# Adding weighted expert rows into a table of x1 rows with accumulating indirect transfers, in place of a combining last stage

## The diff under test

The attention stage stores each tile of `x1` rows twice, to `x1_rows` and to a second table `sum_rows`. The routing stage no longer keeps the way back. It writes a table `token_weights` of 16384 x 8 values to device memory instead (one row of 32 bytes per token: its weight for each expert), sends empty places to spare rows behind the table, and zeroes those rows. In the experts' stage SP loads the weights of the experts. POOL issues, per pair, eight gathers of rows for the next pair, eight accumulating indirect transfers that add the result rows of this pair into `sum_rows`, and eight gathers of the 32-byte weight rows; then it waits for the accumulating transfers to land. DVE multiplies each result tile by its weight column (four instructions per block, after the bias) and may overwrite the result tiles only when POOL has seen the transfers of the pair before land (`y_free`). The last stage, now `finish`, loads 1 MB of `sum_rows` per turn in 16 turns with four buffers, takes the statistics of one turn while ACT works on the reciprocal root, normalises the turn before it and stores it.

```diff
...
-        x1d = nc.dram_tensor("x1_rows", [N, D], F32, kind="Internal").ap()
-        yd = nc.dram_tensor("expert_rows", [E * CAP, D], F32, kind="Internal").ap()
+        x1d = nc.dram_tensor("x1_rows", [N + 2 * SPB * P, D], F32, kind="Internal").ap()
+        acc = nc.dram_tensor("sum_rows", [N + 2 * SPB * P, D], F32, kind="Internal").ap()
+        wd = nc.dram_tensor("token_weights", [N + 2 * SPB * P, E], F32, kind="Internal").ap()
-                  vnorm, ramp, out_W, out_b, wg, x1d, keep, ident, ones, banks)
-        idx = ctx.enter_context(nc.sbuf_tensor("slot_token", [P, BLKS], U32))
-        slot = ctx.enter_context(nc.sbuf_tensor("token_slot", [P, TILES, TOPK], U32))
-        wk = ctx.enter_context(nc.sbuf_tensor("token_weight", [P, TOPK, TILES], F32))
-        route(nc, keep, ident, ones, banks, idx, slot, wk)
-        experts(nc, x1d, yd, w1, b1, w2, b2, idx, ident, banks)
-        combine(nc, x1d, yd, slot, wk, out.rearrange("b t d -> (b t) d"))
+                  vnorm, ramp, out_W, out_b, wg, x1d[0:N, :], acc[0:N, :], keep, ident, ones, banks)
+        idx = ctx.enter_context(nc.sbuf_tensor("slot_token", [P, BLKS + 2 * SPB], U32))
+        route(nc, keep, ident, ones, banks, idx, x1d, wd)
+        experts(nc, x1d, acc, wd, w1, b1, w2, b2, idx, ident, banks)
+        finish(nc, acc, out.rearrange("b t d -> (b t) d"))
...
                     yield
                     sp.wait_ge(x1_ready.sem, x1_ready.of(u))
-                    sp.dma_start(x1d.rearrange("(b t) d -> t b d", b=B)[bass.ds(s * P, P), bass.ds(grp * BPU, BPU), :],
-                                 y1).then_inc(x1_stored.sem, 16)
+                    for rows_of in (x1d, acc):
+                        sp.dma_start(rows_of.rearrange("(b t) d -> t b d", b=B)[bass.ds(s * P, P), bass.ds(grp * BPU, BPU), :],
+                                     y1).then_inc(x1_stored.sem, 16)
                     yield
                 rows(xin[:, :, :], 0, 0, x_loaded)
...
         with nc.Block() as block:
+            @block.sync
+            def _(sp):
+                sp.wait_ge(weighed, 1)
+                sp.dma_start(x1d[N:, :].rearrange("(k p) d -> p k d", p=P), zero[:, 0:D].unsqueeze(1).broadcast_to([P, 2 * SPB, D])).then_inc(wd_stored, 16)
+                sp.dma_start(wd[N:, :].rearrange("(k p) e -> p k e", p=P), zero[:, 0:E].unsqueeze(1).broadcast_to([P, 2 * SPB, E])).then_inc(wd_stored, 16)
+                sp.wait_ge(weighed, 2)
+                sp.dma_start(wd[0:N, :].rearrange("(t p) e -> p t e", p=P), weights[:, :, :], allow_slow_non_contiguous=True).then_inc(wd_stored, 16)
+                sp.wait_ge(wd_stored, 48)
+
             @block.gpsimd
             def _(pool):
...
                     st.then(V.tensor_tensor(m[:, 6, :], own[:, k, :], kept[:, k, :], ALU.mult))
-                    V.tensor_copy(slot[:, :, k], m[:, 6, :])
                     st.then(V.tensor_copy(ints[:, 0, k * TILES:(k + 1) * TILES], m[:, 6, :]))
                     st.then(V.tensor_tensor(m[:, 7, :], m[:, 1 + k, :], m[:, 4, :], ALU.mult))
-                    st.then(V.tensor_tensor(wk[:, k, :], m[:, 7, :], kept[:, k, :], ALU.mult))
+                    st.then(V.tensor_tensor(m[:, 7, :], m[:, 7, :], kept[:, k, :], ALU.mult))
+                    if k == 0:
+                        st.then(V.tensor_tensor(weights[:, :, :], oh[:, k, :, :], bc(m[:, 7, :]), ALU.mult))
+                    else:
+                        st.then(V.tensor_tensor(cand[:, :, :], oh[:, k, :, :], bc(m[:, 7, :]), ALU.mult))
+                        V.tensor_tensor(weights[:, :, :], weights[:, :, :], cand[:, :, :], ALU.add).then_inc(weighed, 1)
...
                 dve.wait_ge(cums, 9)
-                V.tensor_copy(idx[:, :], banks[0][:, 0:BLKS])
+
+                st.then(V.scalar_tensor_tensor(none[:, :], banks[0][:, 0:BLKS], 0.0, spare[:, :], ALU.is_equal, ALU.mult))
+                V.tensor_copy(idx[:, BLKS:], zero[:, 0:2 * SPB])
+                V.scalar_tensor_tensor(idx[:, 0:BLKS], banks[0][:, 0:BLKS], -1.0, none[:, :], ALU.add, ALU.add)
                 st.per = st.k
 
...
                 sp.dma_start(b1r[:, :], b1.rearrange("e (m p) -> (e m) p", p=P)).then_inc(b_loaded, 16)
-
-                def body(e, par, pair, n, j):
-                    sp.wait_ge(y_ready, n * 2 + 2)
-                    sp.dma_start(yd.rearrange("(n i p) d -> p n i d", i=SPB, p=P)[:, bass.ds(n, 1), :, :],
-                                 ysb[:, j:j + 1, :, :]).then_inc(y_stored[j], 16)
-                loop(sp, body)
-                for j in range(2):
-                    sp.wait_ge(y_stored[j], 16 * (E * BPE // 2 + 1))
+                for e in range(E):
+                    par = e % 2
+                    sp.wait_ge(expert_done, e + 1)
+                    sp.dma_start(w1s[:, par, :, :], w1[e, :, :].rearrange("(k p) n -> p k n", p=P)).then_inc(w_loaded[par], 16)
+                    sp.dma_start(w2s[:, par, :, :], w2[e, :, :].rearrange("(k p) n -> p k n", p=P)).then_inc(w_loaded[par], 16)
+                    if e > 1:
+                        sp.wait_ge(y_ready, (e - 1) * BPE)
+                    sp.dma_start(b2s[:, par, :], b2[e:e + 1, :].broadcast_to([P, D])).then_inc(w_loaded[par], 16)
+                for par in range(2):
+                    sp.wait_ge(w_loaded[par], E // 2 * 48)
 
             @block.gpsimd
             def _(pool):
-                def begin(e, par):
-                    pool.wait_ge(expert_done, e + 1)
-                    pool.dma_start(w1s[:, par:par + 1, :, :], w1[bass.ds(e, 1), :, :].rearrange("e (k p) n -> p e k n", p=P)).then_inc(w_loaded, 16)
-                    pool.dma_start(w2s[:, par:par + 1, :, :], w2[bass.ds(e, 1), :, :].rearrange("e (k p) n -> p e k n", p=P)).then_inc(w_loaded, 16)
-                    pool.dma_start(b2s[:, par, :], b2[bass.ds(e, 1), :].broadcast_to([P, D])).then_inc(w_loaded, 16)
-
-                def body(e, par, pair, n, j):
+                def gather(n, j):
                     pool.wait_ge(xg_used, n + 1)
                     pool.sem_inc(passed, 1)
                     pool.tensor_copy(icur[:, j, :], idx[:, bass.ds(n * SPB, SPB)]).then_inc(idx_ready, 1)
                     for i in range(SPB):
                         nc.gpsimd.indirect_dma_start(out=xg[:, j, i, :], out_offset=None, in_=x1d[:, :],
                                                      in_offset=bass.IndirectOffsetOnAxis(ap=icur[:, j, i:i + 1], axis=0)).then_inc(gathered[j], 16)
-                loop(pool, body, begin)
+                def scatter(pair, n, j):
+                    pool.wait_ge(y_ready, n + 1)
+                    pool.sem_inc(passed, 1)
+                    pool.tensor_copy(iout[:, j, :], idx[:, bass.ds(n * SPB, SPB)]).then_inc(iout_ready, 1)
+                    pool.wait_ge(iout_ready, n + 1)
+                    pool.sem_inc(passed, 1)
+                    for i in range(SPB):
+                        nc.gpsimd.indirect_dma_start(out=acc[:, :], out_offset=bass.IndirectOffsetOnAxis(ap=iout[:, j, i:i + 1], axis=0),
+                                                     in_=ysb[:, j, i, :], in_offset=None, compute_op=ALU.add).then_inc(y_stored[j], 16)
+                def weigh(j):
+                    for i in range(SPB):
+                        nc.gpsimd.indirect_dma_start(out=wr[:, j, i, :], out_offset=None, in_=wd[:, :],
+                                                     in_offset=bass.IndirectOffsetOnAxis(ap=icur[:, j, i:i + 1], axis=0)).then_inc(weights_in[j], 16)
+                for j in range(2):
+                    gather(j, j)
+                    weigh(j)
+                with pool.Fori(0, pairs) as pair:
+                    for j in range(2):
+                        pool.wait_ge(weights_in[j], pair * PAIR + PAIR)
+                        pool.sem_inc(passed, 1)
+                        gather(pair * 2 + (j + 2), j)
+                    for j in range(2):
+                        scatter(pair, pair * 2 + j, j)
+                    for j in range(2):
+                        weigh(j)
+                    for j in range(2):
+                        pool.wait_ge(y_stored[j], pair * PAIR + PAIR)
+                        pool.sem_inc(passed, 1)
+                    pool.sem_inc(y_free, 1)
+                for j in range(2):
+                    pool.wait_ge(y_stored[j], PAIR * pairs)
+                    pool.wait_ge(gathered[j], PAIR * (pairs + 1))
+                    pool.wait_ge(weights_in[j], PAIR * (pairs + 1))
 
             @block.vector
             def _(dve):
                 V = nc.vector
                 dve.sem_inc(xg_used, 2)
                 for j in range(2):
-                    dve.sem_inc(y_stored[j], 16)
+                    dve.sem_inc(y_free, 1)
                 dve.sem_inc(ring.freed["dve"], ring.count["dve"])
 
...
-                    dve.wait_ge(y_stored[j], pair * 16 + 16)
+                    dve.wait_ge(y_free, pair + 2)
                     for t in range(SPB // 2):
```

(47 more changed lines are left out.)

107 lines of the change are left out of this document (29 added, 78 removed).

## What the kernel has to compute

```
scores = softmax(x1 @ wg)                      # 8 experts
top-2 experts per token, weights g0, g1 normalised to sum 1
each expert takes at most CAP = 4096 tokens, in token order, first choices first
y[e] = gelu(rows_of_expert_e @ w1[e] + b1[e]) @ w2[e] + b2[e]
out  = layernorm(x1 + g0*kept0*y(first choice) + g1*kept1*y(second choice))
```

## The kernel as it stood

| | us |
|---|---|
| median of three runs | 5939.71 |
| the three runs | 5938.71, 5939.71, 5969.02 |
| the profiled execution, its own time | 5967.04 |
| span of its profile | 5965.4 |
| PE busy in the span | 5158.8 |
| DVE busy | 2928.0 |
| ACT busy | 1756.1 |
| POOL busy | 538.5 |

### Profiler output for the unedited kernel

One profiled execution on the slowest core, in us unless ns is written; L12 is line 12 of the kernel. 1 busy time (PEld: TensorE's weight loads), 2 busy tenths in 40 slices (PEclk: granted clock), 3 DMA queues, 4 the chain that ended last, 5 costly groups with the idle time before them and its releaser, 6 DMA issues. The chain is left out here.

```text
span 5965.4 us, 218898 instructions
## 1 busy us (share of the span) xinstructions
PE 5158.8 (86%) x98967; PEld 3328.7 (56%) x98967; DVE 2928.0 (49%) x6701; ACT 1756.1 (29%) x2887; POOL 538.5 (9%) x657
## 2 busy tenths in 40 slices
PE   5999999999999999999999658999999999999400
PEld 3555565656656565656565535666666666666300
DVE  6667676767667676767676384000000001000255
ACT  3333333333333343434333101212212211211122
POOL 0000000000000000000000001111111111111376
PEclk9899899999999999999998679999999999999755
DMA  1000000000000000000000001111111111111365
GB/s 30 18 15 22 19 18 22 19 22 15 22 19 20 21 18 22 18 22 19 22 19 18 14 4 40 50 33 50 49 35 47 36 49 50 35 50 35 96 190 174
DMA packets 170008, 220.32 MB, mean 37 GB/s; under 512 B 32306, under 2 KB 148083, under 8 KB 169075
## 3 DMA queue, kind: packets, MB, share of 16 engines
q1 hardware_dynamic: 122994, 106.02, 5.6%
q0 software_dynamic: 29312, 84.97, 4.9%
q10 hardware_dynamic: 16896, 16.78, 0.8%
HBM read 138.50 MB, written 67.11 MB: 34 GB/s over the span
## 5 line engine op out<-in xcount | busy, mean ns | idle before, releaser
L1407 PE MATMUL bank<-gathered_T,w1s 128*128 128x512 f32 x2048 | 928.8, 613 | 67.6 <-DVE gathered_T L1350 67.6
L1418 PE MATMUL bank<-w2s,hidden_T 128*128 128x256 f32 x4096 | 894.6, 379 | 0.0
L1418 PEld LDWEIGHTS bank<-w2s,hidden_T 128*128 128x128 f32 x4096 | 775.7, 190 | 117.8 <-issue 15.3
L1377 ACT ACTIVATE hidden_T<-bank,b_expert 128x512 f32<-128x512 f32 x512 | 352.0, 687 | 1544.4 <-PE bank L1407 1544.4
L1407 PEld LDWEIGHTS bank<-gathered_T,w1s 128*128 128x128 f32 x2048 | 399.3, 196 | 559.5 <-issue 557.8
L1357 DVE TENSOR_TENSOR result_rows<-bank,b2s 128x512 f32<-128x512 f32 x128 | 88.6, 692 | 1217.7 <-PE bank L1418 1217.7
L900 PE MATMUL bank<-xT_and_z_out,ctrlW 128*128 128x512 f32 x768 | 383.9, 623 | 4.3 <-issue 4.3
L900 PE MATMUL bank<-np,p20W 128*128 128x512 f32 x768 | 375.3, 619 | 7.1 <-DVE conv_out L693 4.4
L1350 DVE COPY gathered_T<-bank 128x512 f32<-128x512 f32 x128 | 88.6, 692 | 557.8 <-PE bank L1396 541.9
L1136 POOL MEMSET tri<- 128x128 f32 x1 | 0.2, 209 | 3430.5 <-POOLq L337 3430.5
L1038 PEld LDWEIGHTS bank<-yb,bd_v 32*32 32x32 f32 x16384 | 188.7, 114 | 210.5 <-issue 209.9
(11 more groups left out here) (287 smaller groups left out, 7624.7 us busy)
## 6 DMA issues: line engine op xcount, KB each, us to landing
expert_rows<-result_rows SPq DMA_DIRECT2D x64, 512.0 KB, 2.9
x<-L_attn_hidden SPq DMA_DIRECT2D x33, 512.0 KB, 3.8
out_squares<-L_attn_hidden SPq DMA_DIRECT2D x32, 512.0 KB, 3.6
x_rows<-x SPq DMA_DIRECT2D x32, 512.0 KB, 3.1
x_rows_sb<-x_rows SPq DMA_DIRECT2D x32, 512.0 KB, 4.3
out<-out_rows ACTq DMA_DIRECT2D x32, 512.0 KB, 3.1
w1s<-L_ffn_w POOLq DMA_DIRECT2D x8, 1024.0 KB, 5.9
w2s<-L_ffn_w POOLq DMA_DIRECT2D x8, 1024.0 KB, 7.8
```

The costliest lines, as they stand in the source:

```text
L1377: nc.scalar.activation(hT[:, j, m, :], ring["h", j, m][:, :], ACT.Gelu, bias=b1e[:, par, m:m + 1]).then_inc(hT_ready, 1)
L1407: ins = nc.tensor.matmul(ps[:, :], w1s[:, par, k, m * P:(m + 1) * P], xgT[:, j, k, :], start=k == 0, stop=k == 1)
L1418: ins = nc.tensor.matmul(ps[:, i * D:(i + 1) * D], hT[:, j, m, s0:s0 + P], w2s[:, par, m, :], start=m == 0, stop=m == MT - 1)
```

## On the chip

The kernel now needs 2.6% less time.

The changed kernel takes 5791.8 us (median of 4 runs, 5782.2 to 5804.4) against 5939.2 us for the kernel before (4 runs beside it, 5921.6 to 5969.0). The ratio is 0.974, 95% interval 0.971 to 0.977: 147 us less, faster, and 8 us from the forecast of 5800. The two profiled executions differ by more, 169.8 us, because the one before lies 28 us above its median and the one after 5.5 us above.

What follows compares the result with a forecast made beforehand. The last stage was taken as bound by POOL's issue of indirect transfers, the experts' stage by PE. Terms -238+18+37+19+3+1 = -160 took the profiled 5967 us to 5807; forecast 5800 us, range 5740 to 5870.

Steps and rivals of the forecast that it cites:

- The last stage: Final stage without gathers: 110 us of DVE turns, 8 us waiting and the ends, about 130 us, saving 238 us.
- The rival that the transfers bind it: Last stage: loads and stores in each other's way at 182 GB/s, 195 us instead of 130, total 5872; chance 0.15.
- The handover: From the experts' last bias to the last stage's first load: about 20.5 us where 3.9 pass, +18 us (15 to 45).
- The border: Between pairs in the experts' stage: multiplications ahead of DVE's copies, +1.2 us each (0.5 to 2.0), +37 us over 31.
- The clock: PE's w1 matmuls after pair borders: all 31 fall to half rate, 11 more at 1.7 us, +19 us (0 to 30).
- The accumulating transfer: Experts' stage, POOL: rival that adding transfers are dear, binding from 4.6 us each, about 6040 us at 5.5; chance 0.10.
- What was costed at nothing: Experts' stage: POOL's work, DVE's wait for `y_free` and SP's weight loads; routing's weight-table store: all hidden, 0 us.
- Routing: Routing and attention: three more passes and small steps, less two casts, and an earlier first gather: +3 us (0 to 10).
- 27 us above the median, which is what 16 fallen clocks cost: Profiled run before, at pair borders: if so, runs after meet at 5807 us; otherwise the median goes to 5780.
- the sum of -160: Whole kernel: -238+18+37+19+3+1 against the profiled 5967 us, giving 5807 us.

Runs made afterwards that it cites:

- experiment 9: Changed kernel with only the first of each turn's eight tiles normalised in the last stage, all statistics kept: 5766.1 us (one run), last stage 104.6 us.
- experiment 5: Changed kernel with PE turning the next pair's first block ahead of the last output tile of the pair before: 5616.5 us, ratio 0.946.
- experiments 2 and 3: Changed kernel with plain scatters instead of adding ones: 5776.5 us (one run); changed kernel with eight more weight-row gathers per pair: 5793.5 us, ratio 0.975.
- experiment 8: Changed kernel with eight buffers instead of four in the last stage: 5750.8 us (one run), last stage 105.4 us.
- experiment 10: Changed kernel with early turning of the next pair's first block, no spare weight gathers and eight last-stage buffers: 5634.4 us, ratio 0.947; again 5628.7 us, 0.944.
- experiments 10 and 12: The first has its own line; the second is not described in the text given.

## Afterwards

### Why the prediction held, step by step

**The last stage** (130 us, -238): right in kind, 13 us too long. The term that was too large is "6.5 us, and some 0.4 us for the semaphores ... 16 turns = 110 us". Measured: DVE busy for 93.7 us and 0.5 of gaps. The durations of the earlier trace rows were too long for the new loop (0.81 us a tile against 93.7/128 = 0.73), and the semaphores cost almost nothing, because statistics of one turn and normalising of the turn before fill each other's waits. The waiting for transfers was taken at 8 us and measured at 11.3 (17.1 less the first load); the ends, taken at 11.3 us, came to 11.5: 6.0 to the first statistics and 5.5 for the last store.

**The rival that the transfers bind it** (195 us at 182 GB/s) is out as a price: they ran at 284 GB/s, and at 321 where they alone were the limit. Its reason, engine time close to DVE's, was right: experiment 9 found the transfers' floor at 104.6 us, not 195.

**The handover** (+18): measured +26.7, inside its 15 to 45. The step that failed is the list of what follows the last bias: the drain of POOL's queue was not on it, 7.9 us. (Its own terms, 20.5 us against 3.9, make +16.6 and not +18.) It stood in the trace of before, where it ended long before the others were done. One of its rows there:

```profile
L1304 POOLq DRAIN  x1: 8791/8791/8791, 5494.5 to 5494.5; - x1
```

It began at 5494.5 us and was over 90 us ahead of the end of that stage. The change made POOL the last to finish, and so uncovered it. The other part is the accumulating transfer, 1.87 us with its gap instead of 1.26: four times 0.6. These two, 7.9 and 2.4 us, are the whole difference to 16.6; the multiplications, the index copy, the gathers and the landing came within 0.3 us each of what they were taken at.

**The border** (+37): measured +20.5 us. "I take +1.2 us" was too much; 0.66 us came, just above the lower bound of 0.5. The two readings that were off are the price of one multiplication (1.14 us for four instead of 4 x 0.37), and the branch: not just most of the 0.8 us ahead of the first copy was hidden, but all of it.

**The clock** (+19): measured +22.7 us. The forecast that all 31 borders fall came true. The gaps that dropped it are about 3.0 us, not the 3.6 expected, and five blocks came back later (17.0 to 17.1 us), which the prediction had only as a bound. In the changed kernel all 31 gaps were followed by the lower clock, in the kernel before 20 of 31 shorter ones, and in experiment 5, which leaves gaps of at most 1.1 us, none: its first blocks took 13.9 to 14.0 us. The rule of the Trainium skill cited in the prediction ("TensorE: Matmul & The Clock Gate", section "Why this matters for your kernels"), that idle gaps put PE back to half rate, agrees with the changed kernel; of the gaps before, 11 were not followed by the lower clock, and what decided between them was not tried.

**The accumulating transfer**: the rival had it bind the stage from 4.6 us on, and the sign of being right was "near 1 us each". It took 1.57 us, 1.87 with its gap, and POOL was busy for 0.46 of the experts' stage. So the rival is out, but the ground against it, that a gather's issue doesn't depend on what its bytes do, did not carry over: the addition alone cost 0.6 us.

**What was costed at nothing** stayed at nothing: POOL in the experts' stage (experiments 2 and 3), the new wait on `y_free` (the eight weight gathers after which POOL sets it ended at 4862.41, 20.8 us after the end of the pair at 4841.6; DVE's first bias of the next pair came at 4868.89), SP's weight loads, and the store of the weight table (13.9 us to landing, beside DVE's list loop).

**Routing** (+3): +4.7 us, within 0 to 10.

**Median and profiled run.** The step "27 us above the median, which is what 16 fallen clocks cost" is not shown. Attention alone, with equal code, took between 3407 and 3479 us in the profiled executions with two stores. That spread is enough for the 27 us, and no row ties them to the border; only one execution of the kernel before was traced. The forecast chose 5800 between 5780 and 5807 on this ground. Between the traces the sum of -160 met -169.8 through errors that partly cancel: the last stage gained 13 us more than said, the border lost 16 less, the handover lost 9, the clock 4, attention 5 and routing 2 more. So the mechanism held, but for the drain that was missing from it, and that the median came within 8 us of the forecast is in part luck.

**What stays open**: why attention takes 3407 us in one execution and 3479 in another, both with two stores. The time is not lost in one place: the 32 units take 97 to 112 us each but for the last, and in the long executions the mean is about 2 us higher (71 us over 32 units between the extremes). It is PE's time. The shortest, experiment 8's:

```profile
0.00:3407.50 3407.50, 3113.95 (x91778) 1996.89 (x91778) 2347.85 (x5221) 1277.69 (x2217) 4.57 (x19) 0.93 0.08 25
```

The same 91778 matmuls keep PE busy for 3114.0 us here, at a granted clock of 0.93, and for 3186.3 us in the longest (experiment 10), at 0.91; PE's idle time is 294 and 292 us. What brings the clock down there was not tried.

### What to carry to other kernels

Work moved from a stage of its own under a stage with another limit was free wherever the covering engine kept working, and cost time at the points where that engine waits: here between two pairs and at the end of the stage. So list these points first, and see whether the waiting engine can be handed its next input earlier; in the experts' stage that was worth 150 us, as much as the change itself (147 us). For the engine that becomes the last to finish, look up in the trace of before also what its sequencer does after its last instruction.

### What was not expected of the hardware

- The drain of POOL's queue at the end of the experts' stage took 7.9 us in the changed kernel, 6.6 without the spare gathers, 5.1 with the eight extra gathers per pair, 9.2 with plain scatters, and 8.8 in the kernel before. In experiments 10 and 12 it took 6.9. What sets its length was not tried.
- An indirect transfer that adds occupied POOL for 1.57 us, one that only writes for 0.98, a gather for 0.95; landing 3.8 us for the adding one, 2.4 for the writing one and 2.7 for a gather of as many bytes. The prediction put the danger at 3.6 times a gather, gap included (4.6 us); it was 1.5 times (1.87 us).
- Loads and stores of 1 MB together ran at 321 GB/s with the DMA engines busy for 0.98 of the stage; the 182 GB/s of the stage before came with 0.60.
- After the clock fell, the first w1 block of a pair took 15.4 to 15.7 us in most pairs, but about 17.05 us in five, with equal gaps ahead.
